# The adjacency is transposed and squared inside the first layer's last graph; no block of its own between layers one and two

### Which function is being tuned?

```python
# x: (8, 1024, 128) f32; adj: (1024, 1024) of zeros and ones
x = layernorm(x + L0(x, adj, W, b_lin, b))          # masked attention over h = x@W + b_lin
x = layernorm(x + L1(x, adj, adj, W1, W2, W3))      # the layer in which adj is squared
x = layernorm(x + L2(...)); x = layernorm(x + L3(...))

def _slconv(x, adj, S, W):                          # L1: three of these, S is adj too
    support = jnp.einsum('bnf,fh->bnh', x, W)
    weighting = adj * S
    return jnp.einsum('nm,bmh->bnh', weighting, support)
```

### What was edited?

The block between the layers is gone. In the last graph of the first layer each of the 8 steps gets one row tile of it: TensorE transposes 8 pieces of 128x128 into pX (read as bf16), ScalarE squares the 128x1024 into `a2t`. `a2t` is allocated before the first layer, and the float adjacency `a_f`, used only in the first graph, lies in the same bytes. GpSimd splits x of graph 0 into its high and low part in step 2 of the last graph, into buffers that now live over both layers; VectorE at the start of the second layer splits only graph 1.

```diff
--- before.py
+++ after.py
@@ -58,40 +58,6 @@
 
 class Keep:
     pass
-
-
-
-
-def turn_adjacency(nc, keep):
-
-    BY_VECTOR = (1, 4)
-    with ExitStack() as ctx:
-        m = Mem(nc, ctx, "adj")
-        turned = m.sb("turned", [P, len(BY_VECTOR), N], BF16)
-        pt = [m.ps(f"pt{mt}", [P, N], BF16) for mt in range(NT)]
-        tr_done, ev_act, ev_dve = m.sem("tr_done"), m.sem("ev_act"), m.sem("ev_dve")
-        block = ctx.enter_context(nc.Block())
-
-        @block.tensor
-        def _(pe):
-            for mt in range(NT):
-                for t in range(NT):
-                    last = nc.tensor.transpose(pt[mt][:, t * P:(t + 1) * P], keep.neg_a[:, t, mt * P:(mt + 1) * P], keep.ident_b[:])
-                last.then_inc(tr_done, 1)
-
-        @block.scalar
-        def _(act):
-            for mt in sorted(set(range(NT)) - set(BY_VECTOR)):
-                act.wait_ge(tr_done, mt + 1)
-                nc.scalar.activation(keep.a2t[:, mt, :], pt[mt][:], ACT.Square).then_inc(ev_act, 1)
-
-        @block.vector
-        def _(dve):
-            for n, mt in enumerate(BY_VECTOR):
-                dve.wait_ge(tr_done, mt + 1)
-                nc.vector.tensor_copy(turned[:, n, :], pt[mt][:]).then_inc(ev_dve, 1)
-                dve.wait_ge(ev_dve, 2 * n + 1)
-                nc.vector.tensor_tensor(keep.a2t[:, mt, :], pt[mt][:], turned[:, n, :], ALU.mult).then_inc(ev_dve, 1)
 
 
 
@@ -281,12 +247,14 @@
         pX = m.ps("pX", [P, BANK])
 
         START = [pX[:], pS[0][:, 0, :], pS[0][:, 1, :], pS[1][:, 0, :], pE[0][:], pE[1][:]]
-        a_f = m.sb("a_f", [P, NT, N])
+        a_f = nc.alloc_sbuf_tensor_at("l0_a_f", [P, NT, N], F32, offset=keep.a2t_at)
         adj_in = [m.sem(f"adj_in{t}") for t in range(NT)]
         s = {n: m.sem(n) for n in (
             "x_in0", "x_in", "zeroed", "ident_done", "ident_cast", "neg_done", "w_in", "passed", "x_cur", "xb_done", "x_ps", "x_left",
             "hT_done", "hi_done", "s_ps", "t_done", "u_done", "l_done",
-            "e_done", "et_ps0", "et_ps1", "et_done0", "et_done1", "v_ps", "oT_done", "o_ps", "rinv_done", "y_done")}
+            "e_done", "et_ps0", "et_ps1", "et_done0", "et_done1", "v_ps", "oT_done", "o_ps", "rinv_done", "y_done",
+            "adj_ps", "adj_left", "next_hi")}
+        pA = pX[:].bitcast(BF16)
 
         CREDIT = {"t_done": 2, "et_ps1": 4, "et_done0": 1, "et_done1": 1, "v_ps": 2, "o_ps": 2, "y_done": 1, "x_left": 1}
         w_in = s["w_in"]
@@ -299,6 +267,10 @@
         def free(eng, name, use):
 
             eng.wait_ge(s[name], use + 1)
+
+        def last_graph(at, st):
+            now = at(st)
+            return now and isinstance(now[0], int) and now[0] == NB - 1 and now[2] == st
 
         @block.sync
         def _(sp):
@@ -379,11 +351,21 @@
                     last = nc.tensor.transpose(pV[:, 1, i2 * P:(i2 + 1) * P], oT[:, ib % 2, i2 * P:(i2 + 1) * P], keep.ident[:])
                 last.then_inc(s["o_ps"], 1)
 
+            def turn_adjacency(mt):
+
+                free(pe, "x_left", NB * NP)
+                pe.wait_ge(s["adj_left"], mt)
+                for t in range(NT):
+                    last = nc.tensor.transpose(pA[:, t * P:(t + 1) * P], keep.neg_a[:, t, mt * P:(mt + 1) * P], keep.ident_b[:])
+                last.then_inc(s["adj_ps"], 1)
+
             def step(at, st):
                 if now := at(st):
                     turn(*now)
                 if (behind := at(st - 3)) and behind[2] % 2 == 1:
                     turn_out(behind[0], behind[1], behind[2] // 2)
+                if last_graph(at, st):
+                    turn_adjacency(st)
                 if st in PREP and (later := at(st + STEPS)):
                     prepare(later[0], later[1], PREP.index(st))
                 if ahead := at(st + 3):
@@ -431,6 +413,11 @@
                     nc.scalar.copy(et[st // 2 % 2][:, 4 * k:4 * k + 4, (st % 2) * P:(st % 2 + 1) * P],
                                    pE[k][:].rearrange("p (j i) -> p j i", i=P)).then_inc(s[f"et_done{k}"], 1)
 
+            def square_adjacency(mt):
+
+                act.wait_ge(s["adj_ps"], mt + 1)
+                nc.scalar.activation(keep.a2t[:, mt, :], pA, ACT.Square).then_inc(s["adj_left"], 1)
+
             def copy_sum(b, par, ib):
                 done(act, "v_ps", b * PAIRS + ib + 1)
                 free(act, "o_ps", b * PAIRS + ib)
@@ -441,6 +428,8 @@
                     exponential(*ahead)
                 if now := at(st):
                     evacuate(*now)
+                if last_graph(at, st):
+                    square_adjacency(st)
                 if st in PREP and (later := at(st + STEPS)):
                     prepare(later[0], later[1], PREP.index(st))
                 if (behind := at(st - 2)) and behind[2] % 2 == 1:
@@ -478,6 +467,13 @@
                 nc.gpsimd.tensor_tensor(xb[:, par], x_t.rearrange("p (t c) -> p t c", c=C),
                                         bo[:, None, :].broadcast_to([P, NT, C]), ALU.add).then_inc(s["xb_done"], 1)
 
+            def split_next():
+
+                x_0, part = keep.x_all[:, 0:BC], slice(BC, 2 * BC)
+                nc.gpsimd.tensor_copy(keep.n_hi[:, part], x_0).then_inc(s["next_hi"], 1)
+                pool.wait_ge(s["next_hi"], 1)
+                nc.gpsimd.tensor_tensor(keep.n_lo[:, part], x_0, as_f32(keep.n_hi[:, part]), ALU.subtract)
+
             def step(at, st):
                 if st == 0 and (later := at(st + STEPS)):
                     take_x(later[0], later[1])
@@ -487,6 +483,8 @@
                     b, par, ib = behind[0], behind[1], behind[2] // 2
                     norm.pool(nc, pool, y[:, ib % 2], keep.x_all[:, bass.ds(b * BC + ib * PW, PW)].rearrange("p (t c) -> p t c", c=C),
                               b * PAIRS + ib, ib % 2)
+                if last_graph(at, st) and st == 2:
+                    split_next()
 
             add_bias(0, 0, keep.x_all[:, 0:BC])
             walk(pool, STEPS, 0, 4, step)
@@ -629,7 +627,7 @@
         w2_hi, w2_lo = m.sb("w2_hi", [P, B1 * H2], F32R), m.sb("w2_lo", [P, B1 * H2], F32R)
         w3 = m.sb("w3", [P, B2, C])
 
-        n_hi, n_lo = ([m.sb(f"n_{k}{g}", [P, NT * H1], F32R) for g in range(G)] for k in ("hi", "lo"))
+        n_hi, n_lo = [keep.n_hi, m.sb("n_hi1", [P, NT * H1], F32R)], [keep.n_lo, m.sb("n_lo1", [P, NT * H1], F32R)]
         f_hi, f_lo = ([m.sb(f"f_{k}{g}", [P, B1 * N], F32R) for g in range(G)] for k in ("hi", "lo"))
         h2t = [m.sb(f"h2t{g}", [P, B2, BANK]) for g in range(G)]
         zt = m.sb("zt", [P, G, HALVES, BANK])
@@ -842,8 +840,9 @@
                         dve.wait_ge(dve_out, (r + 1) * dp + order.count("d", job))
                         norm.vector(nc, dve, y[:, n], group, n)
 
-            for g in range(G):
-                split_x(g, g)
+            for name in ("x_hi", "x_lo"):
+                dve.sem_inc(s[name], 1)
+            split_x(1, 1)
             dve.wait_ge(s["w_in"], 48)
             split_weights(nc, dve, ((w1_f[:], w1_hi[:], w1_lo[:]), (w2_f[:], w2_hi[:], w2_lo[:])), s["w_split"])
             with dve.Fori(0, NB // G - 1) as r:
@@ -1646,11 +1645,16 @@
         keep.w_qkv = m.sb("w_qkv", L3_W.shape)
         keep.has_edge = m.sb("has_edge", [P, NT])
         keep.k_stage, keep.q_stage = (nc.dram_tensor(n, (2, P, N), F32, kind="Internal").ap() for n in ("k_stage", "q_stage"))
-        layer0(nc, x, adj, L0_W, L0_b_lin, L0_b, keep)
         with ExitStack() as graph:
-            keep.a2t = Mem(nc, graph, "graph").sb("a2t", [P, NT, N], F32R)
-            turn_adjacency(nc, keep)
-            layer1(nc, L1_W1, L1_W2, L1_W3, keep)
+            g = Mem(nc, graph, "graph")
+            keep.a2t_at = nc.sbuf_base
+            keep.a2t = g.sb("a2t", [P, NT, N], F32R)
+            with ExitStack() as first:
+                f = Mem(nc, first, "first")
+                H1 = L1_W1.shape[1]
+                keep.n_hi, keep.n_lo = (f.sb(f"n_{k}0", [P, NT * H1], F32R) for k in ("hi", "lo"))
+                layer0(nc, x, adj, L0_W, L0_b_lin, L0_b, keep)
+                layer1(nc, L1_W1, L1_W2, L1_W3, keep)
             layer2(nc, L2_W1, L2_b1, L2_g1, L2_be1, L2_W2, L2_b2, L2_g2, L2_be2, L3_W, keep)
         layer3(nc, keep, out)
```

### What does the profiler show before the change?

The page is one execution under the profiler, slowest core; times in us unless marked ns, Lnnn a source line. Parts: engine busy times, 40 slices in busy tenths (PEclk is TensorE's granted clock), DMA queues, the critical chain, the costliest instruction groups (busy, mean ns, idle before and its releaser), DMA issues. The chain is left out here.

```text
span 1534.5 us, 27803 instructions
## 1 busy us (share of the span) xinstructions
PE 1415.8 (92%) x9364; PEld 1100.4 (72%) x9364; DVE 1035.2 (67%) x2095; ACT 911.9 (59%) x1667; POOL 267.9 (17%) x406
## 2 busy tenths in 40 slices
PE   6999999979999999999589853899999999999997
PEld 4788888858888888888478432666666666666665
DVE  5988888943342242332378564789888898889897
ACT  3666666652141141232423556899998898889896
POOL 1244433310010010100180022011111111111112
PEclk9999999989999999999889975899999999999999
DMA  7000000000000000000000001352533334251510
GB/s 223 1 1 1 0 0 0 0 25 1 1 0 0 0 0 0 0 0 0 13 1 1 0 0 30 101 136 70 126 90 92 90 94 126 56 144 36 145 39 15
DMA packets 39939, 63.64 MB, mean 41 GB/s; under 512 B 4896, under 2 KB 22688, under 8 KB 39840
## 3 DMA queue, kind: packets, MB, share of 16 engines
q1 hardware_dynamic: 39456, 61.56, 15.4%
q10 hardware_dynamic: 384, 0.79, 0.2%
HBM read 39.26 MB, written 18.87 MB: 38 GB/s over the span
## 5 line engine op out<-in xcount | busy, mean ns | idle before, releaser
L1583 DVE CUSTOM_DVE_ANT_0 l_e_s<-l_pS,keep_neg_a 128x1024 f32<-128x1024 f32 x256 | 311.9, 1219 | 32.3 <-PE l_pS L1459 24.7
L1531 ACT ACTIVATE l_e_s<-l_e_s,l_rmin 128x1024 f32<-128x1024 f32 x256 | 296.3, 1157 | 15.0 <-DVE l_rmin L1583 14.5
L1442 PEld LDWEIGHTS l_pE<-keep_ident,l_e_s 128*128 128x128 f32 x2048 | 222.0, 141 | 97.3 <-issue 86.1
L1442 PE MATMUL l_pE<-keep_ident,l_e_s 128*128 128x128 f32 x2048 | 279.7, 280 | 8.5 <-issue 5.6
L679 PE MATMUL l_ps<-graph_a2t,l_n_hi 128*128 128x512 f32 x512 | 200.9, 392 | 4.4 <-DVE l_n_lo L802 4.4
L679 PE MATMUL l_ps<-graph_a2t,l_n_lo 128*128 128x512 f32 x512 | 200.3, 391 | 0.0
L1459 PE MATMUL l_pS<-l_k,l_q 128*128 128x512 f32 x512 | 192.7, 458 | 8.2 <-DMA l_q<-l_lo_s 8.2
L1539 ACT COPY l_et<-l_pE 128x512 f32<-128x512 f32 x256 | 148.9, 582 | 36.8 <-PE l_pE L1442 34.7
L1592 DVE COPY l_et<-l_pE 128x512 f32<-128x512 f32 x192 | 132.1, 688 | 16.7 <-PE l_pE L1442 15.7
L1473 PE MATMUL l_pV<-l_et,l_v_n 128*32 128x256 f32 x2048 | 136.4, 385 | 0.0
L140 POOL TENSOR_TENSOR l_ln_ve<-l_ln_mv,l_ln_consts 128x2 f32<-128x2 f32 x64 | 12.8, 200 | 673.4 <-DVE l_ln_mv L127 673.4
(11 more groups left out here) (219 smaller groups left out, 2524.9 us busy)
## 6 DMA issues: line engine op xcount, KB each, us to landing
l_k<-k_stage SPq DMA_DIRECT2D x28, 512.0 KB, 8.1
l_q<-q_stage SPq DMA_DIRECT2D x56, 256.0 KB, 5.0
keep_x_all<-in_x SPq DMA_DIRECT2D x8, 512.0 KB, 7.1
l_a_f<-in_adj SPq DMA_DIRECT2D x8, 512.0 KB, 9.4
out_x<-l_y SPq DMA_DIRECT2D x32, 128.0 KB, 1.8
k_stage<-l_hi_s SPq DMA_DIRECT2D x7, 512.0 KB, 2.6
k_stage<-l_lo_s SPq DMA_DIRECT2D x7, 512.0 KB, 3.6
q_stage<-l_hi_s SPq DMA_DIRECT2D x7, 512.0 KB, 2.6
```

The lines of the kernel that those rows point to most:

```text
L1442: last = nc.tensor.transpose(pE[k][:, j * P:(j + 1) * P], e_s[:, st % 4, (4 * k + j) * P:(4 * k + j + 1) * P], keep.ident[:])
L1531: nc.scalar.activation(e_s[:, st % 4, :], e_s[:, st % 4, :], ACT.Exp, bias=rmin[:, st:st + 1], scale=-1.0, accum_out=rsum[:, st // 8, st % ...
L1583: nc.vector.tensor_tensor_reduce(out=e_s[:, st % 4, :], in0=pS[st % 2][:].rearrange("p a b -> p (a b)"), in1=keep.neg_a[:, 2 * ib + i2, :] ...
```

### What were the times without the change?

| | before |
|---|---|
| median of 3 runs | 1536.39 us (1536.36 to 1538.33) |
| time of the profiled execution | 1536.33 us |
| its span in the profile | 1534.5 us |
| mean granted TensorE clock | 0.963 |
| TensorE matmul busy | 1415.8 us, 92% |
| VectorE busy | 1035.2 us, 67% |
| ScalarE busy | 911.9 us, 59% |
| GpSimd busy | 267.9 us, 17% |

### What was expected?

The prediction took a chain of waits to bound the stretch between the layers, and TensorE the last graph: 1536.4 - 10.0 + 2.8 + 0.3 + 0.2 + 0.4 = 1530.1 us, range 1528.4 to 1532.4.

### Did it help?

Run time stayed within half a per cent, down by 0.3%.

The changed kernel takes 1532.64 us (median of 12 runs, 1531.39 to 1533.92) against 1536.38 us (12 runs, 1535.78 to 1538.53). The ratio is 0.997, 95% interval 0.9961 to 0.9978: faster by about 0.3%. It was forecast at 1530.1 us with a range to 1532.4; the median lies 0.24 us above that range.

What follows compares the result with a forecast made beforehand.

Steps and rivals of the forecast that it cites:

- The block and the split leave the chain of waits between the layers: Between the layers: with the block gone and x split beforehand, the second layer's first matmul starts 10.0 us earlier.
- TensorE sets the pace in the last graph: Last graph of the first layer: TensorE is always busy, so added transposes cost 2.8 us, plus 0.3 for changing matmul kinds.
- ScalarE has room for the squares, so they cost nothing: Last graph: ScalarE idles 2.42 and 1.11 us in alternate steps, a square of 1.02 us fits either; nothing counted.
- GpSimd's split costs VectorE 0.2 us: Last graph: GpSimd splits x in its idle time and may slow a VectorE operation or two, 0.2 us.
- The clock at the start of the second layer, 0.4 us: Second layer's first matmuls: partly at 1.2 GHz again after about 4 us of TensorE idle, 0.4 us more.
- Behind the junction all moves as one: From the second layer on: everything shifts together, with no further gain or loss counted.
- The strongest way to the other side: Last graph: squares delay copies or exponentials TensorE awaits; 8 steps lose 11.2 us against 10.0 saved, about 1538 us; slower: 0.03.

### Why the direction was right and the gain too large

The main cause of the 3.7 us is the junction: between the last x and the second layer's first matmul 10.36 us shrank to 0.81 us, and 4.08 of those 9.55 us were paid back in the last graph, which grew from 40.38 to 44.46 us. The forecast had 6.3 us. Of the 2.6 us that are missing, the traces give 0.5 to the junction, 0.8 to the last graph (4.08 in place of 3.3), 0.5 to the code behind the third layer's start and 0.1 to the start of the last graph, and give 0.2 back in the second layer. The last 0.9 us are the distance between the two traced executions (4.7 us) and the medians (3.7 us). The forecast's steps, one by one:

- **The block and the split leave the chain of waits between the layers: right, 9.55 us in place of 10.0.** It was taken that the second layer's matmul would start as soon after the last x as the old block's first transpose did (0.35 us). It took 0.81 us in the changed kernel, and 0.79 us behind the last square where the block was put back and only the split stayed with GpSimd. What ended TensorE's wait in both was a count that VectorE's queue adds at the start of the block; in the old block TensorE waited for nothing of the kind. Whether this makes the 0.46 us was not tested.
- **TensorE sets the pace in the last graph: right, and its term was too small.** Transposes and squares without the split added 3.72 us, where 2.8 and 0.3 had been forecast. The rate was misread: "22 transposes in 1 us" came from a window's count, and that counts every instruction that touches the window, with matmul spans of over 0.2 us that overlap; only 18 start in it. In one piece of 64 at full clock, put behind the last graph in a further kernel, the first and the last start lay 3.52 us apart, so 3.52 / 63 = 56 ns each, 0.45 us for 8; each of the steps 0, 1, 3 and 4 of the last graph became about 0.5 us longer. The Trainium skill, "TensorE: Matmul & The Clock Gate", section "Wait — 56ns, not 53.3ns?", gives 55.6 ns from start to start for back-to-back matmuls of 128 columns at full clock; the trace agrees. The late steps 5, 6 and the tail paid as well, 0.37 to 0.49 us each, where only two of three were counted.
- **ScalarE has room for the squares, so they cost nothing: right except in one late step.** With the transposes taken away, and the squares and the split left, the last graph was 42.51 us long, 2.13 us more than before the change: 1.35 us of that came in the step of the split, 0.77 us in step 6, in which a square stands ahead of an exponential that TensorE awaits, and nothing in the others.
- **GpSimd's split costs VectorE 0.2 us: too low.** A VectorE minimum of 1.22 us took 2.60 us beside GpSimd's subtract in the changed kernel. It showed with 0.36 us there, and with 1.35 us where the transposes were not in the graph. The costs of the two parts hide under one another: they do not add.
- **The clock at the start of the second layer, 0.4 us: right in kind, small in size.** The layer began with 10 matmuls at half pace, from its first one on, in place of 8 before; from its first matmul to the third layer's it took 0.17 us more. Holding the clock up with 64 or 72 transposes that nobody reads took 2.1 us off the same stretch, and with 72 the median fell from 1533.24 to 1531.60 us on one chip.
- **"Behind the junction all moves as one": wrong.** With the same code behind it, the part from the third layer's first matmul to the end took 762.4 to 766.0 us over eight traces, two traces of the very same kernel among them 2.0 us apart (763.1 and 765.1). The granted clock of one 10 us stretch of the fourth layer was 0.83 in one and 0.66 in the other. That is as much as half the effect. A traced execution of these kernels lay up to 2.7 us off its kernel's median.

The strongest way to the other side, each step losing transposes and a square (11.2 us), did not come: the whole graph lost 4.08 us.

What stays open: how the 0.37 us by which step 6 grew divide between TensorE's work and ScalarE's order; in the other steps the squares alone cost nothing, so the growth there came with the transposes. A kernel with the transposes and without the squares was not run. Open too is why the kernel with only the split put back on VectorE took 1535.11 us, 2.5 us more than the changed kernel, where the gap and the last graph together make 1.3 us.

### What carries over to other kernels?

Work moved from a gap between layers into a stretch in which one engine is full is paid there at that engine's rate; here 7.92 us of gap cost 3.72 us, which is worth it, while the split alone earned 1.54 us of gap and cost 1.35 (1537.41 us against 1536.88 before, no difference). Beside the transposes the same split earned 1.63 us of gap and cost 0.36: what a part is worth depends on what else fills the stretch. Price such work by the spacing of starts in an unbroken row, not by the count of a window. Run each part of a change alone, and the whole without it, before crediting it, and where the same kernel's traces differ by 2 us in code that nobody touched, judge effects of that size by the section they act on.

### What did the runs show of the hardware?

- A VectorE operation with two SBUF inputs (128x1024 f32, 1.22 us alone) stands still beside a GpSimd tensor-tensor of the same size: 2.60, 3.09 and 3.11 us in three kernels, each ending 1.1 us behind GpSimd's. The Trainium skill, "GPSIMD Engine Reference", section "1. Specifications", names contention on SBUF with VectorE instructions that have two SBUF inputs; the traces agree, and put its size at nearly the whole overlap.
- How long TensorE stays at 1.2 GHz after idling varies for the same idle time: with 4.8 us of idle ahead, the second layer began with 10 matmuls at half pace in the changed kernel (in both its traces) and with 13 in the one without the transposes, at 0.2 us each. With 4.39 us ahead there were 8 (the kernel before), with 2.79 us none (the block put back, the split with GpSimd). The Trainium skill, "TensorE: Matmul & The Clock Gate", section "What's actually happening", says that the activity window is free-running and does not reset when a kernel starts, so that the transition point varies. By that rule the spread of unchanged code is expected, and the two traces of the changed kernel agree.
- 64 transposes of 128x128 in bf16 in idle time, 3.7 us of work (and 72 in another run), held the granted clock at 1.00 over the junction; the next matmuls ran at full pace from the first.
